# Third GRU stage of a four-part graph network: ScalarE's tanh moved ahead of its odd table copies, VectorE's three operations for the new state spread between its even copies

## The chip, the core and the metric

The kernel runs on one NeuronCore of a Trainium2 chip. TensorE (PE) multiplies and transposes into PSUM, a small memory of eight banks; VectorE (DVE), ScalarE (ACT) and GpSimd (POOL) do the rest; SyncE (SP) issues transfers. The five engines each have their own instruction stream and meet only through semaphores. The metric is the device time of one execution in microseconds. Before the change it is 6666.83 us, the median of three runs (6666.24 to 6672.35).

## The reference

The model takes 6250 nodes with 128 features and 100000 edges, and adds four blocks to `x`, each on `h = relu(layernorm(x))`: a weighted neighbour sum (L0), a gated graph network with three GRU layers (L1), a relational layer with 16 relations (L2) and a mean-aggregating layer (L3). What matters here is the third GRU layer of L1, and what L2 needs from the normalised sum of it:

```
for i in range(3):
    m = h @ conv_weight[i]
    agg = segment_sum(edge_weight[:, None] * m[src], dst)
    # _gru_cell(agg, h):
    r = sigmoid(i_r + h_r);  u = sigmoid(i_z + h_z)
    n = tanh(i_n + r * h_n)
    h = (1.0 - u) * n + u * h
x = x + h
h = relu(layernorm(x))
srcs_dense = einsum('nd,rdo->rno', h, w_rel)      # 16 relations: the table
srcs = alphas[rels] * srcs_dense[rels, src]
```

All arithmetic here is f32.

## The kernel before

The nodes are cut into 49 tiles of 128, and these into NG = 13 groups of four (the last has one tile). Each graph layer first runs a gather pass (GpSimd fetches rows by index, TensorE and VectorE sum them by destination), then a stage that goes through the groups. The first two GRU layers have a short stage. The third, with `ph = G2`, does more, because it also writes the table of L2: for every tile t a row block of 16 x 128 numbers per node, 2048 columns, made in four **parts** of 512 columns. A group has 16 parts, numbered 0 to 15 below: parts 0 to 3 are its first tile, 4 to 7 the second, 8 to 11 the third, 12 to 15 the fourth.

The stage is software-pipelined by the helper `unrolled`: in round s it runs each listed step on group s - lag, in the listed order. So in round s the GRU arithmetic is that of group s, the residual sum (`gru_x`) that of group s-1, the normalisation (`normalise`) that of group s-2, its transposed copy (`next_in`, `next_copy`) that of group s-3 and the table that of group s-4. There are 17 rounds. Rounds 0 to 3 have no table part, rounds 4 to 12 have both, rounds 13 to 16 have the table and no GRU.

Every engine has its own list, and runs it strictly in order:

- TensorE (rounds with both): transpose the new h back (`gru_back`), transpose the aggregate (`gru_in`), parts 0 to 3, the six gate matmuls (`gru_gates`), parts 4 to 9, `next_in`, parts 10 to 15. Even parts go to PSUM bank 6, odd ones to bank 7. A part waits until the previous part of its own bank has been copied out (`s_te`).
- VectorE copies the even parts out (`table_even`, line 1407), ScalarE the odd ones (`table_odd`, line 1755), each into one of two table buffers, `t_buf[t % 2]`. A tile's first copies wait until the store of the tile two before it has landed (`s_ts`).
- VectorE before: even parts 0, 2; `gru_x`; `gru_n` (lines 1381 and 1382, the argument of tanh); parts 4, 6, 8; `gru_h` (lines 1390 to 1392: `h - n`, times `z`, plus `n`); parts 10, 12, 14.
- ScalarE before: `copy_in`; parts 1, 3; the two sigmoids (`gates_rz`, lines 1728 and 1730); parts 5, 7, 9; tanh (`gate_n`, line 1734); `normalise` (line 1594, four instructions); `next_copy` (line 1747); parts 11, 13, 15.
- SyncE stores each finished tile (`table_out`, 1 MB, line 527), and between the second and the third tile of a group the normalised rows of group s-2 (`rows_out`, 256 KB, line 532).
- GpSimd computes the deviations for the normalisation (lines 592 and 594), and scatters 13 chunks per group for a later layer (line 601).

After the last round the gather pass of L2 starts, once every store has landed.

Of the kernel before, what the change touches and what calls it, by code (L numbers as in the profile page):

```python
# [5 lines left out]
ALU = mybir.AluOpType  # L6
# [94 lines left out]
def gnn_kernel(nc, a, out):  # L101
# [4 lines left out]
    with ExitStack() as ctx:  # L106
# [308 lines left out]
        def feat(g):  # L415
            return HT[:, bass.ds(g * GN * P, tiles(g) * P)]

        def of(t, g):
            return t[:, 0:tiles(g) * P]
# [544 lines left out]
        def _(dve):  # L964
# [377 lines left out]
            for l in range(LAYERS):  # L1342
                k = PASS_L1 + l
                if k == PASS_L1 + 1:
                    link(V.tensor_single_scalar(lo_i, pos[:], P - 1, ALU.bitwise_and))
                    V.tensor_copy(lo_f, lo_i)
                    link(V.tensor_single_scalar(pos[:], pos[:], 7, ALU.logical_shift_right))
                if k in PASS_ORDER:
                    link(V.tensor_copy(hi_f, pos[:]))
                    j = PASS_ORDER[k][0] * (TB // B4)  # L1350
                    if k == PASS_L1 + 1:
                        places(j, 0)
                        link.leave(1, link.k)
                lead_in(k, rel, w_l)
                dve.wait_ge(s_zero, 1 + NG * l)
                args = (HNA, D, rel, w_l, b_i)
                if k == PASS_PLACE:
                    gather_pass(k, 0, PLACE_AT, *args)
                    gather_pass(k, PLACE_AT, NRD, *args, place)
                    link.part(NRD - 1 - PLACE_AT, 8, 4)  # L1360
                else:
                    def order_and_relation(r, u, k=k):
                        order(PASS_ORDER[k][0] // 2 + r // HALF, r % HALF, u)
                        if k == PASS_L1 + 2:
                            relation(r, u)
                            if r == FEED and u == 0:

                                link(V.tensor_copy(src_f, ix_src[:, 0:ET]))
                                link(V.scalar_tensor_tensor(ix_t, src_f, float(R), rl[:], ALU.mult, ALU.add))
                                signal(s_ix)  # L1370

                    for r in range(NRD):
                        one_round(k, r, RD if r < NRD - 1 else RD - LEAD, *args, order_and_relation)
                    link.leave(1, link.k)
                ph = G0 + l

                def gru_n(i):
                    first.turn(i, 3)
                    dve.wait_ge(s_a3, b("a3", ph) + 3 * i + 2)
                    dve.wait_ge(s_a4, b("a4", ph) + 3 * i + 1)  # L1380
                    first(V.scalar_tensor_tensor(of(tS, i), bank(3, i), b_hh[:, 2:3], of(rS, i), ALU.add, ALU.mult))
                    V.tensor_tensor(of(tS, i), of(tS, i), bank(2, i), ALU.add).then_inc(s_a8, 1)

                def gru_h(i):
                    dve.wait_ge(s_a4, b("a4", ph) + 3 * i + 3)
                    dve.wait_ge(s_a5, b("a5", ph) + i)
                    if l < LAYERS - 1:
                        dve.wait_ge(s_a10, b("a10", ph) + i)
                    new = of(dS, i)
                    first(V.tensor_tensor(new, feat(i), of(nS, i), ALU.subtract))  # L1390
                    first(V.tensor_tensor(new, new, of(zS, i), ALU.mult))
                    V.tensor_tensor(new, new, of(nS, i), ALU.add).then_inc(s_a8, 1)

                def gru_x(i):
                    dve.wait_ge(s_a5, b("a5", ph) + i + 1)
                    last.turn(i, 1)
                    last(V.tensor_tensor(xg(i), xg(i), bank(5, i), ALU.add))
                    V.sem_inc(s_a7, 1)
                    norm_step(G2, i)

                def table_even(part):
                    def step(i):
                        for t, c in table_parts(i, *PARTS[part]):
                            if c % 2 == 0:
                                dve.wait_ge(s_tm, 4 * t + c + 1)
                                dve.wait_ge(s_ts[t % 2], 16 * (1 + t // 2))
                                V.tensor_copy(t_buf[t % 2][:, c * BANK:(c + 1) * BANK], ps[:, 6, :]).then_inc(s_te[1], 1)  # L1407
                    return step

                if l < LAYERS - 1:  # L1410
                    unrolled([(0, gru_n), (0, gru_h), (1, rows_copy(ph))])
                else:
                    unrolled([(4, table_even(0)), (1, gru_x), (0, gru_n), (4, table_even(1)), (0, gru_h),
                              (4, table_even(2))])
                    norm.leave(NG, 2)
                    last.leave(NG, 1)
                first.leave(NG, 3)
# [144 lines left out]
        def _(act):  # L1562
# [140 lines left out]
            for l in range(LAYERS):  # L1703
                ph = G0 + l
                if PASS_L1 + l == PASS_PLACE:

                    act.wait_ge(s_qrdy, 1)
                    act.dma_start(q_flat.rearrange("(b p h) -> p b h", p=TB, h=BLK), Q).then_inc(s_qst, 16)
                    act.wait_ge(s_qst, 16)
                    q_of = q_flat.rearrange("(j c) -> j c", c=PB * BLK)  # L1710
                    for j in range(PLACES):
                        if j >= 2:
                            act.wait_ge(s_pl, j - 1)
                        act.dma_start(Qb[:, j % 2, :], q_of[j:j + 1, :].broadcast_to((P, PB * BLK))) \
                            .then_inc(s_qld[j % 2], 16)
                elif PASS_L1 + l == PASS_L1 + 1:
                    with act.Fori(0, 2) as i:
                        for part in range(2):
                            order(i, part)
                elif PASS_L1 + l == PASS_L1 + 2:  # L1720
                    for v in range(*PASS_ORDER[PASS_L1 + l]):
                        order(v // 2, v % 2)

                def gates_rz(i):
                    act.wait_ge(s_a3, b("a3", ph) + 3 * i + 1)
                    if not (isinstance(i, int) and i == 0):
                        act.wait_ge(s_a8, b("a8", ph) + 2 * i)
                    A.activation(of(rS, i), bank(0, i), ACT.Sigmoid, bias=b_rz[:, 0:1]).then_inc(s_a4, 1)
                    act.wait_ge(s_a3, b("a3", ph) + 3 * i + 3)
                    A.activation(of(zS, i), bank(1, i), ACT.Sigmoid, bias=b_rz[:, 1:2]).then_inc(s_a4, 1)  # L1730

                def gate_n(i):
                    act.wait_ge(s_a8, b("a8", ph) + 2 * i + 1)
                    A.activation(of(nS, i), of(tS, i), ACT.Tanh, bias=b_ih[:, 2:3]).then_inc(s_a4, 1)

                def keep(i):
                    hold(s_a8, b("a8", ph) + 2 * i + 2)
                    A.copy(feat(i), of(dS, i)).then_inc(s_a10, 1)

                def hg_used(i):  # L1740
                    if not (isinstance(i, int) and i == 0):
                        act.wait_ge(s_a9, b("a9", G2) + i)
                    act.wait_ge(s_hst, 16 * (stores(G2) + i))

                def next_copy(i):
                    hold(s_a9, b("a9", G2) + i + 1)
                    A.copy(feat(i), bank(5, i)).then_inc(s_a10, 1)

                def table_odd(part):
                    def step(i):  # L1750
                        for t, c in table_parts(i, *PARTS[part]):
                            if c % 2 == 1:
                                act.wait_ge(s_tm, 4 * t + c + 1)
                                act.wait_ge(s_ts[t % 2], 16 * (1 + t // 2))
                                A.copy(t_buf[t % 2][:, c * BANK:(c + 1) * BANK], ps[:, 7, :]).then_inc(s_te[0], 1)
                    return step

                if l < LAYERS - 1:
                    unrolled([(0, copy_in(ph)), (1, keep), (0, gates_rz), (0, gate_n)])
                else:  # L1760
                    unrolled([(0, copy_in(ph)), (4, table_odd(0)), (0, gates_rz), (4, table_odd(1)), (0, gate_n),
                              (2, normalise(G2, into_hg, hg_used)), (3, next_copy), (4, table_odd(2))])
            act.wait_ge(s_att, 1)
            A.activation(alog[:, 1:2], alog[:, 0:1], ACT.Sigmoid, bias=ab2[:]).then_inc(s_att, 1)
# [47 lines left out]
```

## Time and profile before

| | |
|---|---|
| median of 3 runs | 6666.83 us |
| profiled execution, its own time | 6669.71 us |
| its span, first to last instruction | 6667.9 us |
| mean granted TensorE clock | 0.605 |
| busy over the span: PE, DVE, ACT, POOL | 50%, 56%, 13%, 72% |
| chain that ended last, by engine | POOL 45%, DMA 19%, issue 17%, PE 13%, DVE 4%, ACT 1% |
| table stores, each 1 MB | 49 |

The span of the third stage is a small part of the whole: its rounds lie between about 4258 and 4576 us. The shares over the whole span describe the gather passes, where GpSimd's issue of row gathers leads; what ends last in the stage has to be read from views that are limited to it. "PEclk" is the granted clock of TensorE as a share of 2.4 GHz. In the timelines, an instruction's start is given first, then its length, and behind it in brackets the idle time of its engine before it and what ended this.

### The profile page before, as it was taken

The numbers are of one execution on the slowest core, as the hardware profiler recorded it, in microseconds if no ns is written. First come the engines' busy times: TensorE is split into PE (matmuls) and PEld (weight loads), VectorE is DVE, ScalarE is ACT, GpSimd is POOL, SyncE is SP. The second block draws the span as 40 slices with busy tenths as digits, with TensorE's granted clock in tenths as the row PEclk, the third lists the DMA queues.
The fourth block names the chain that finished last, engine by engine and source line by source line (L and its number), as shares of the span: only waits on it lengthen the run. The fifth ranks groups of instructions, "written<-read, shape, count | busy, mean of one in ns | idle before, by whom it ended". The sixth has DMA issues, their size and how long they took to land.

```text
span 6667.9 us, 87916 instructions
## 1 busy us (share of the span) xinstructions
PE 3315.7 (50%) x13560; PEld 2689.4 (40%) x13561; DVE 3763.7 (56%) x13397; ACT 875.1 (13%) x2172; POOL 4813.1 (72%) x5075
## 2 busy tenths in 40 slices
PE   3444445444447455545755554596444444444444
PEld 3333334333334444544444443333333333333333
DVE  6666665666666656656566664444454445343334
ACT  1000002000002111111311110143333333000000
POOL 6777776777773777777777777665777775777775
PEclk5555556555557676676776665697555555555556
DMA  5333332333332222222122222244222222121112
GB/s 142 107 106 104 105 107 71 73 74 74 73 74 50 52 53 53 53 53 53 44 52 52 53 53 53 56 186 148 52 51 52 52 52 53 52 53 52 53 52 58
DMA packets 259678, 468.33 MB, mean 70 GB/s; under 512 B 91761, under 2 KB 164690, under 8 KB 253155
## 3 DMA queue, kind: packets, MB, share of 16 engines
q0 software_dynamic: 158800, 311.43, 19.2%
q10 hardware_dynamic: 35040, 73.87, 3.5%
q1 hardware_dynamic: 65587, 80.28, 3.4%
q8 instruction: 85, 1.39, 0.1%
q14 instruction: 166, 1.36, 0.1%
HBM read 389.97 MB, written 77.27 MB: 70 GB/s over the span
## 4 chain that ended last, share of the span: by engine, by line
POOL 45%; DMA 19%; issue 17%; PE 13%; DVE 4%; ACT 1%; DVEq 0%; POOLq 0%; SPq 0%; ACTq 0%
POOL G L577 44%; DMA G<-h_rows,ix_src 17%; PE ps L678 12%; DMA G<-t_rows,pos 1%; POOL by_src L601 1%; PE ps L737 0%; DVE HNA L1135 0%; DVE M L1115 0%; DMA t_rows<-G 0%; DVEq L1124 0%; DVE bst L1052 0%; DVE gate L1518 0%; ACT G L1772 0%; DVE X L1135 0%; ACT HNA L1594 0%
## 5 line engine op out<-in xcount | busy, mean ns | idle before, releaser
L577 POOL DMA_INDIRECT G<-h_rows,ix_src x3928 | 3751.6, 955 | 1313.8 <-issue 1052.6
L678 PE MATMUL ps<-G,M 128*128 x10000 | 2551.2, 420 | 3177.4 <-SPq L501 2372.0
L678 PEld LDWEIGHTS ps<-G,M 128*128 128x128 f32 x10000 | 2161.6, 308 | 3528.2 <-issue 3520.6
L1135 DVE TENSOR_TENSOR HNA<-HNA,ps 128x128 f32 (+1 forms) x3328 | 957.7, 288 | 1404.1 <-PE ps L678 1393.9
L1115 DVE TENSOR_SCALAR M<-irow,rel,w_l 128x128 f32<-128x128 f32 x3328 | 1199.4, 364 | 212.2 <-issue 206.3
L577 POOL DMA_INDIRECT G<-t_rows,pos x784 | 749.5, 956 | 265.6 <-issue 227.0
L1135 DVE TENSOR_TENSOR HTA<-HTA,ps 128x129 f32 x840 | 243.4, 290 | 545.9 <-PE ps L678 544.8
L1696 ACT ACTIVATE sorting<-sorting,pk 128x128 f32<-128x128 f32 x784 | 250.6, 390 | 1451.6 <-DVE sorting L1311 1449.1
L678 PE MATMUL ps<-sorting 128*128 128x128 f32 x1568 | 434.4, 374 | 0.9 <-ACT sorting L1696 0.7
L1772 ACT ACTIVATE G<-G,pk 128x128 f32<-128x128 f32 x784 | 314.7, 402 | 688.8 <-DMA G<-t_rows,pos 688.3
L1135 DVE TENSOR_TENSOR X<-X,ps 128x128 f32 x832 | 238.9, 287 | 229.2 <-PE ps L678 228.1
L678 PEld LDWEIGHTS ps<-sorting 128*128 128x128 f32 x1568 | 364.7, 286 | 2.5 <-issue 2.3
L1113 DVE TENSOR_SCALAR M<-irow,rel 128x128 f32<-128x128 f32 x832 | 255.8, 312 | 61.6 <-issue 61.5
L1113 DVE TENSOR_SCALAR M<-irow,hs_t 128x128 f32<-128x128 f32 x840 | 251.0, 300 | 67.9 <-issue 67.9
L601 POOL DMA_INDIRECT by_src<-chunks,cix x224 | 223.8, 999 | 73.7 <-issue 66.4
L678 PE MATMUL ps<-big,HTA 128*128 128x512 f32 x392 | 193.6, 629 | 18.0 <-DVE G L1407 17.9
L1669 ACT COPY gate<-ps 128x512 f32<-128x512 f32 (+1 forms) x39 | 21.6, 553 | 1257.5 <-PE ps L737 1257.5
L1594 ACT ACTIVATE HG<-X,nbias,rstd 128x128 f32<-128x128 f32 x74 | 30.7, 493 | 990.3 <-POOL nbias L594 990.3
L1665 ACT COPY gate<-ps 128x512 f32<-128x512 f32 (+1 forms) x26 | 14.9, 574 | 1020.8 <-PE ps L737 1020.8
L1311 DVE TENSOR_TENSOR sorting<-irow,gate 128x256 f32<-128x256 f32 x392 | 148.7, 421 | 0.3
L1311 DVE TENSOR_TENSOR sorting<-irow,hs_t 128x256 f32<-128x256 f32 x392 | 148.5, 420 | 0.0
L592 POOL TENSOR_TENSOR rstd<-var_e,mhalf 128x4 f32<-128x4 f32 (+1 forms) x52 | 52.5, 1009 | 127.2 <-DVE nmean L1059 126.7
(258 smaller groups left out, 2186.0 us busy)
## 6 DMA issues: line engine op xcount, KB each, us to landing
G<-h_rows,ix_src POOLq DMA_INDIRECT x3928, 2.5
t_rows<-G SPq DMA_DIRECT2D x49, 1024.0 KB, 3.9
HTA<-in_edge_attr_n ACTq DMA_DIRECT2D x50, 500.0 KB
HTA<-in_edge_attr ACTq DMA_DIRECT2D x50, 500.0 KB
sorting<-q_flat ACTq DMA_DIRECT2D x98, 196.0 KB, 3.3
G<-t_rows,pos POOLq DMA_INDIRECT x784, 2.5
h_rows<-HS SPq DMA_DIRECT2D x30, 256.0 KB
h_rows<-HNA SPq DMA_DIRECT2D x24, 256.0 KB
```

Of the source, the lines that this page charges most:

```text
L577: return nc.gpsimd.indirect_dma_start(to, None, table, bass.IndirectOffsetOnAxis(ap=ix, axis=0))
L592: nc.gpsimd.tensor_tensor(rstd[:, at], var_e[:, at], mhalf[:, 0:tiles(i)], ALU.pow).then_inc(s_rs, 1)
L601: nc.gpsimd.indirect_dma_start(by_src, bass.IndirectOffsetOnAxis(ap=cix[:, c:c + 1], axis=0), chunks[:, v, k * CH:(k + 1) * CH], None).the ...
L678: return nc.tensor.matmul(dst, lhsT, rhs, start=start, stop=stop, skip_group_check=True)
L1113: ins = V.tensor_scalar(M[:, slot, :], irow[:], at, None, ALU.is_equal)
L1115: ins = V.tensor_scalar(M[:, slot, :], irow[:], at, weight[:, bass.ds(s, 1)], ALU.is_equal, ALU.mult)
L1135: V.tensor_tensor(to, to, ps[:, u % SLOTS, 0:n], ALU.add).then_inc(s_add, 1)
L1311: ins = V.tensor_tensor(to[:, q, k:k + 2], row, lanes(t[:, bass.ds(j * B4 + k, 2)], P, P), ALU.is_equal)
L1594: ins = A.activation(dst(i, j), X[:, bass.ds(i * GN + j, 1), :].rearrange("p t d -> p (t d)"), ACT.Relu, bias=nbias[:, bass.ds(i * GN + j, ...
L1669: A.copy(of(aT, i), bank(4, i)).then_inc(s_a2, 1)
L1696: ins = A.mul(to, to, pk[:, bass.ds(j * B4 + k, 1)])
L1772: A.mul(G[:, u, 0:D], G[:, u, 0:D], a_l[:, bass.ds(i * RING + u, 1)]).then_inc(s_arr[PASS_L2], 1)
```

## The change

VectorE's `gru_h` is cut into three steps, one operation each, and its table copies are cut at other places, so that the even parts 4, 6 and 8 stand around them. ScalarE's `gate_n` is listed ahead of the odd parts 4 to 9 rather than behind them. TensorE's, SyncE's and GpSimd's lists are the same. In the first two GRU layers the split steps follow each other directly, as the operations did before.

```
-                    new = of(dS, i)
-                    first(V.tensor_tensor(new, feat(i), of(nS, i), ALU.subtract))
-                    first(V.tensor_tensor(new, new, of(zS, i), ALU.mult))
-                    V.tensor_tensor(new, new, of(nS, i), ALU.add).then_inc(s_a8, 1)
+                    first(V.tensor_tensor(of(dS, i), feat(i), of(nS, i), ALU.subtract))
+                def gru_h_mul(i):
+                    first(V.tensor_tensor(of(dS, i), of(dS, i), of(zS, i), ALU.mult))
+                def gru_h_add(i):
+                    V.tensor_tensor(of(dS, i), of(dS, i), of(nS, i), ALU.add).then_inc(s_a8, 1)
...
-                def table_even(part):
+                def table_even(c0, c1):
...
-                    unrolled([(0, gru_n), (0, gru_h), (1, rows_copy(ph))])
+                    unrolled([(0, gru_n), (0, gru_h), (0, gru_h_mul), (0, gru_h_add), (1, rows_copy(ph))])
                 else:
-                    unrolled([(4, table_even(0)), (1, gru_x), (0, gru_n), (4, table_even(1)), (0, gru_h),
-                              (4, table_even(2))])
+                    unrolled([(4, table_even(0, 4)), (1, gru_x), (0, gru_n), (4, table_even(4, 6)), (0, gru_h),
+                              (4, table_even(6, 8)), (0, gru_h_mul), (4, table_even(8, 10)), (0, gru_h_add),
+                              (4, table_even(10, 16))])
...
-                    unrolled([(0, copy_in(ph)), (4, table_odd(0)), (0, gates_rz), (4, table_odd(1)), (0, gate_n),
+                    unrolled([(0, copy_in(ph)), (4, table_odd(0)), (0, gates_rz), (0, gate_n), (4, table_odd(1)),
                               (2, normalise(G2, into_hg, hg_used)), (3, next_copy), (4, table_odd(2))])
```

## Rows read from the trace of the kernel before

**Rows 1.** Busy time by engine, granted clock, DMA share and GB/s, rounds 4 to 12.
```profile
4307.00:4500.00 193.00, 176.78 (x454) 76.44 (x455) 89.33 (x194) 78.13 (x147) 132.49 (x141) 0.96 0.49 183
```
**Rows 2.** Waits of 4310 to 4500: who for whom, total, times, longest.
```profile
PE ps L678 <- DVE G L1407: 15.4, 8, 1.9
```
**Rows 3.** Chain that ended last, round 4: start, length, what.
```profile
4323.78 0.73 ACT gate L1734
...
4326.60 0.69 DVE G L1407
...
4327.34 3.89 PE ps L678 x8
```
**Rows 4.** ScalarE's timeline, round 4.
```profile
4317.76 0.69 ACT L1730 ACTIVATE gate<-ps,b_rz 128x512 f32<-128x512 f32 x1 [1.89 <-PE ps L678]
4319.48 0.58 ACT L1755 COPY G<-ps 128x512 f32<-128x512 f32 x1 [1.03 <-PE ps L678]
4321.39 0.58 ACT L1755 COPY G<-ps 128x512 f32<-128x512 f32 x1 [1.32 <-PE ps L678]
4323.30 0.59 ACT L1755 COPY G<-ps 128x512 f32<-128x512 f32 x1 [1.32 <-PE ps L678]
```
**Rows 5.** VectorE's timeline, round 4 and the start of round 5.
```profile
4316.83 0.69 DVE L1382 TENSOR_TENSOR gate<-gate,ps 128x512 f32<-128x512 f32 x1
4318.62 0.69 DVE L1407 COPY G<-ps 128x512 f32<-128x512 f32 x1 [1.10 <-PE ps L678]
...
4322.44 0.69 DVE L1407 COPY G<-ps 128x512 f32<-128x512 f32 x1 [1.22 <-PE ps L678]
...
4328.50 0.69 DVE L1407 COPY G<-ps 128x512 f32<-128x512 f32 x1 [1.22 <-PE ps L678]
4330.41 0.69 DVE L1407 COPY G<-ps 128x512 f32<-128x512 f32 x1 [1.22 <-PE ps L678]
4333.01 0.69 DVE L1407 COPY G<-ps 128x512 f32<-128x512 f32 x1 [1.90 <-PE ps L678]
```
**Rows 6.** ScalarE's timeline, round 1 (no table): sigmoid, then tanh.
```profile
4280.60 0.69 ACT L1730 ACTIVATE gate<-ps,b_rz 128x512 f32<-128x512 f32 x1 [1.89 <-PE ps L678]
4281.19 0.71 ACT L1734 ACTIVATE gate<-gate,b_ih 128x512 f32<-128x512 f32 x1
```
**Rows 7.** ScalarE's timeline, round 14 (table, no GRU): parts 9 and 11.
```profile
4527.95 0.58 ACT L1755 COPY G<-ps 128x512 f32<-128x512 f32 x1 [1.32 <-PE ps L678]
...
4530.45 0.58 ACT L1755 COPY G<-ps 128x512 f32<-128x512 f32 x1
```
**Rows 8.** VectorE's timeline, round 14: parts 10, 12 and 14.
```profile
4529.25 0.69 DVE L1407 COPY G<-ps 128x512 f32<-128x512 f32 x1 [1.47 <-PE ps L678]
4531.16 0.69 DVE L1407 COPY G<-ps 128x512 f32<-128x512 f32 x1 [1.22 <-PE ps L678]
4533.10 0.69 DVE L1407 COPY G<-ps 128x512 f32<-128x512 f32 x1 [1.25 <-PE ps L678]
```
**Rows 9.** SyncE's DMA queue: the 256 KB stores of three rounds.
```profile
4326.06 0.39 SPq L532 DMA_DIRECT2D h_rows<-HG  x1
...
4349.23 0.39 SPq L532 DMA_DIRECT2D h_rows<-HG  x1
...
4373.88 0.39 SPq L532 DMA_DIRECT2D h_rows<-HG  x1
```
**Rows 10.** One microsecond at the head of a slower round, same columns as rows 1.
```profile
4352.00:4353.00 1.00, 1.00 (x3) 0.34 (x1) 0.69 (x1) 0.00 (x0) 0.69 (x2) 0.50 1.08 442
```
**Rows 11.** TensorE's timeline, round 12 (group of one tile): part 12.
```profile
4513.58 3.89 PE L678 MATMUL ps<-big,HTA 128*128 128x512 f32 x8 [0.42 <-DVE G L1407]
```
**Rows 12.** The table stores of 4310 to 4500, issue to landing.
```profile
DMA to landing us min/median/max: 3.8/3.9/6.1
```
**Rows 13.** Chain that ended last, from 4496 on: a store, and the stage's last.
```profile
4514.44 4.86 DMA t_rows<-G
...
4570.68 5.00 DMA t_rows<-G
```

More of the change, by code:

```diff
@@ L1399, in gru_x @@
                     norm_step(G2, i)
-                def table_even(part):
+                def table_even(c0, c1):
                     def step(i):
-                        for t, c in table_parts(i, *PARTS[part]):
+                        for t, c in table_parts(i, c0, c1):
                             if c % 2 == 0:
```

## The prediction

> **What bounds the kernel now.** I read the third stage by itself, because the shares over the whole span describe the gather passes. First the busy time of the stretch with both GRU and table: TensorE is busy 176.78 of 193 us, VectorE 89.33, ScalarE 78.13, and the DMA engines stand at 0.49 [rows 1]. So TensorE sets the pace, and the question is what its remaining idle time is. The waits answer it: 8 times TensorE waits for VectorE's even table copy, 15.4 us in all, 1.92 each [rows 2]. The chain of waits, followed in one round, shows why the copy is late: it goes from ScalarE's tanh at 4323.78 through VectorE's three operations for the new h to the copy of part 10 at 4326.60, and only then to TensorE's part 12 at 4327.34 [rows 3]. Part 10 itself had long been in PSUM; its copy was queued behind the three operations, and these behind a tanh that ScalarE had queued behind parts 5, 7 and 9 [rows 4].
>
> There is a second loss in the same rounds. The 256 KB stores mark the rounds: from one to the next it is 23.17 us and then 24.65 [rows 9]. This pattern repeats through rounds 4 to 11. In every second round the granted clock falls from 1.00 to 0.50 (2.4 to 1.2 GHz) for some three microseconds as TensorE resumes after its pause [rows 10], and this is where the 1.5 us more are. There are four such rounds.
>
> **The change, part by part.**
>
> *Is tanh ready early enough?* Its argument is complete when `gru_n` ends, at 4316.83 + 0.69 = 4317.52 [rows 5]. The second sigmoid starts at 4317.76 [rows 4]. Rounds 0 to 3 have the two functions back to back already, and tanh starts 0.59 after the sigmoid and takes 0.71 [rows 6]. So it would run from 4318.35 to 4319.06, or 4319.08 with the 0.73 of [rows 3]. What is queued behind it on ScalarE is the copy of part 5, which starts at 4319.48 [rows 4]: 0.4 to spare. No cost. TensorE's parts 4 to 9 and `next_in` stay where they are.
>
> *VectorE's three operations.* The three run from the end of tanh, 4323.78 + 0.73 = 4324.51, to the copy at 4326.60 [rows 3], about 0.7 each. The copies are 1.91 apart and take 0.69, which leaves 1.22 idle [rows 5]. The subtraction waits for tanh, with the copy of part 6 behind it: it would run from 4319.3, when the copy of part 4 (4318.62 + 0.69) is out, to 4320.0, and part 6's copy is due at 4320.53. The multiplication fits between parts 6 and 8 (4321.2 to 4321.9, part 8's copy at 4322.44), the addition between 8 and 10 (4323.1 to 4323.8). All three cost nothing, and the cover has 0.5 us or more each time. The new h is wanted by TensorE only in the next round.
>
> *What is then late?* Parts 10 to 15 without tanh and without the three operations are already in the trace: round 14 has the table and no GRU, with the same order on each engine. Count from the start of part 9's copy on ScalarE. In round 14 (4527.95) part 11's copy starts 2.50 later, part 12's 3.21 and part 14's 5.15 later [rows 7, 8]. In round 4 (4323.30) part 12's copy starts 5.20 later and part 14's 7.11 [rows 4, 5]. So the round loses 1.99 up to part 12 and, because `normalise` and `next_copy` now hold part 11's copy for a moment, 1.96 up to part 14 and from there on. Rounds of 23.17 become 21.21. Eight rounds give 8 x 1.96 = 15.7 us.
>
> *Round 12* has a group of one tile; its operations are short and TensorE idles 0.42 there [rows 11]. Afterwards it runs into a store that the chain shows from 4514.44 on [rows 13]; that store is issued as soon as ScalarE's part 11 is out, which comes about 0.3 earlier without tanh in front. I take 0.3 (0 to 0.5).
>
> *Clock.* Unchanged pauses would leave the four falls. But each fall follows a pause of 1.92, and after the change no pause longer than a few tenths is left in these rounds, just as in round 14. I take it that all four go: 4 x 1.5 = 6.0 us (0 to 6.0). The Trainium skill (TensorE: Matmul & The Clock Gate, the part on HAM oscillation) speaks against this: by its practical rule only gaps clearly longer than these bring the slow clock back, so the falls would not belong to the pause and would stay. The sum would then be 16.0. The trace has them right at the pause, so I go by the trace.
>
> *The table buffers.* This is what gets tight. A tile's first copy must find the store of the tile two before landed. Two places matter. (A) Part 7's copy ends at 4321.97, and part 12's comes at 4323.30 + 3.21 = 4326.51: 4.54 us for the store, where there were 6.53. (B) Part 11's copy would end at 4323.30 + 2.50 + 0.58 = 4326.38, and part 0 of the next group follows part 14 by 4333.01 - 4330.41 = 2.60 [rows 5], so it comes at 4331.05: 4.67 us. A store needs 3.9 in the median, 3.8 at least and 6.1 at most [rows 12]. I take the median, no cost. With the 4.86 of [rows 13] in both places it would be 0.32 + 0.19 = 0.5 a round, 4.1 in all; 6.1 is a rival below. The Trainium skill (DMA: Bandwidth & Descriptors, Anatomy of one DMA) gives about 2.0 us plus the bytes at 436 GB/s, an estimate of 4.4 for 1 MB, and 5.0 at (B), where 256 KB go ahead; by that rule (B) would wait 0.35 a round, 2.8 in all. The trace's median is lower, and is used.
>
> *Elsewhere.* The first two GRU layers keep their order, and so do rounds 0 to 3 and 13 to 16. SyncE's and GpSimd's lists are unmoved; the 256 KB store is only issued 0.6 earlier, with `normalise`. GpSimd's deviations come well ahead of their use in round 4, and are paced by VectorE from the middle of the stage on. The gathers of L2 wait for the last store (4570.68 + 5.00 [rows 13]), so what the stage saves reaches the end whole.
>
> **Sum.** 15.7 + 0.3 + 6.0 = 22.0 us. Against the profiled execution's own 6669.7 (span 6667.9) this is 6647.7. That execution lies 2.9 above the median of the three runs, so for the median I predict 6666.8 - 22.0 = 6644.8 us.
>
> **The rivals.**
>
> 1. *The clock still falls.* The pause goes but the four falls stay, because they come from something with the period of two rounds. For it: they come in every second round though every round has the same pause. Against: they start at the pause, and the table-only rounds have none with the same matmuls. 6666.8 - 16.0 = 6650.8.
>
> 2. *A store is the next wait.* Landing at 4.86 in both places: 22.0 - 4.1 = 17.9 saved, 6648.9. Against: round 14 runs with less time between stores than here.
>
> 3. *The change doesn't do what it says*: the addition or tanh slips behind the next copy, since every slot has only 0.4 to 0.6 to spare on ScalarE and VectorE, and the copy of part 10 is late again. Half of the pause left is 8 x 0.98 = 7.8 less and probably keeps the clock's falls: 6666.8 - 8.2 = 6658.6. With all of it left, 6666.8.
>
> 4. *Slower.* One mechanism: stores landing late at (A) and (B), for the DMA engines get the same megabytes in shorter rounds. It decides from the point at which the excess over 4.54 and 4.67 adds up to more than 1.96 a round, a landing of 5.6. At the slowest seen, 6.1 [rows 12], it is 1.56 + 1.43 - 1.96 = 1.0 longer each round, 8.2 us, with the falls of the clock kept: 6675; and with a fall in every round, 4 x 1.5 more, 6681. Against it: the DMA share is 0.49 [rows 1], and the median is far below.
>
> **How the numbers follow.** The forecast 0.71, rival 1 0.12, rival 2 0.08, rival 3 0.06, rival 4 0.03. The likeliest gives 6644.8; its own range is 6641 to 6649, from the 4 us by which rounds of waiting for a landing can differ and the spread of the runs. The range for 8 in 10 reaches over rivals 1 and 2: 6640 to 6655. About 0.2% (13.3 us) can be told from no change. Forecast, rivals 1 and 2 are beyond it, rival 1 narrowly: faster 0.88. Rival 3 and a part of 4 lie within it: same 0.10. Slower 0.02.
>
> **What would show it.** In the changed profile: TensorE's waits for the even copy of 1.9 us gone from rounds 4 to 11; tanh starting 0.6 after the second sigmoid; one VectorE operation after each of parts 4, 6 and 8; the 256 KB stores 21.2 us apart, all alike; a granted clock near 1.00 throughout; part 12's copy 3.2 after part 9's. I would be wrong if falls of the clock stay (rival 1), if SyncE's stores become what VectorE waits for at part 12 or part 0 (rivals 2 and 4), or if part 5's or part 10's copy is late (rival 3).

## The result, and the profile after

The changed kernel takes 6647.33 us, the median of 11 runs (6644.97 to 6653.55); the kernel before, timed beside it, 6669.23 (6666.24 to 6672.35). The ratio is 0.997, with a 95% interval of 0.9962 to 0.9977: 15 to 25 us faster. The profiled execution takes 6646.52 us, its span is 6644.7.

The waits of 4307 to 4500 (who for whom, total, times, longest) answer to [rows 2]. TensorE waits for the even copy three times instead of eight, 0.6 at most. Only one of the three lies in rounds 4 to 11 (0.54); the other two are in round 12, which this stretch now takes in (0.62, and 0.55 that the kernel before has there as well, at 4507). What VectorE waits for in its turn, three times, is now a store of the table.

```profile
DVE G L1410 <- DMA t_rows<-G: 6.3, 3, 2.6
...
PE ps L678 <- DVE G L1410: 1.7, 3, 0.6
```

SyncE's 256 KB stores mark the rounds, as in [rows 9]. They are 21.34 us apart, then 21.94, then 21.35, and so on to round 11, where 23.17 and 24.65 alternated:

```profile
4323.55 0.39 SPq L532 DMA_DIRECT2D h_rows<-HG  x1
...
4344.89 0.39 SPq L532 DMA_DIRECT2D h_rows<-HG  x1
...
4366.83 0.39 SPq L532 DMA_DIRECT2D h_rows<-HG  x1
...
4388.18 0.39 SPq L532 DMA_DIRECT2D h_rows<-HG  x1
```

The busy time and granted clock of rounds 4 to 11 answer to [rows 1] (same columns: PE, PEld, DVE, ACT, POOL, clock, DMA share, GB/s). TensorE is busy 169.46 of 170 us, and the clock's mean, which was 0.96 with falls at the heads of four rounds [rows 10], is 1.00:

```profile
4307.00:4477.00 170.00, 169.46 (x440) 71.13 (x440) 86.56 (x192) 76.84 (x143) 127.25 (x136) 1.00 0.54 203
```

ScalarE's timeline of round 4 answers to [rows 4]. The second sigmoid, tanh right behind it, the copies of parts 5, 7 and 9, the normalisation, and the copy of part 11:

```profile
4315.81 0.69 ACT L1735 ACTIVATE gate<-ps,b_rz 128x512 f32<-128x512 f32 x1 [1.89 <-PE ps L678]
4316.39 0.71 ACT L1739 ACTIVATE gate<-gate,b_ih 128x512 f32<-128x512 f32 x1
4317.52 0.59 ACT L1760 COPY G<-ps 128x512 f32<-128x512 f32 x1 [0.42 <-PE ps L678]
4319.43 0.58 ACT L1760 COPY G<-ps 128x512 f32<-128x512 f32 x1 [1.32 <-PE ps L678]
4321.39 0.58 ACT L1760 COPY G<-ps 128x512 f32<-128x512 f32 x1 [1.38 <-PE ps L678]
4321.88 1.65 ACT L1599 ACTIVATE HG<-X,nbias,rstd 128x128 f32<-128x128 f32 x4
...
4323.89 0.58 ACT L1760 COPY G<-ps 128x512 f32<-128x512 f32 x1
```

VectorE's timeline of the same round answers to [rows 5]: the copies of parts 4, 6, 8, 10, 12, 14 and of the next group's part 0, with the subtraction (now L1389), the multiplication (L1392) and the addition (L1395) in the gaps:

```profile
4316.67 0.69 DVE L1410 COPY G<-ps 128x512 f32<-128x512 f32 x1 [1.10 <-PE ps L678]
4317.27 0.68 DVE L1389 TENSOR_TENSOR gate<-HTA,gate 128x512 f32<-128x512 f32 x1
4318.63 0.69 DVE L1410 COPY G<-ps 128x512 f32<-128x512 f32 x1 [0.67 <-DVE gate L1389]
4319.24 0.68 DVE L1392 TENSOR_TENSOR gate<-gate 128x512 f32<-128x512 f32 x1
4320.59 0.69 DVE L1410 COPY G<-ps 128x512 f32<-128x512 f32 x1 [0.67 <-DVE gate L1392]
4321.20 0.68 DVE L1395 TENSOR_TENSOR gate<-gate 128x512 f32<-128x512 f32 x1
4322.69 0.69 DVE L1410 COPY G<-ps 128x512 f32<-128x512 f32 x1 [0.81 <-PE ps L678]
4324.60 0.69 DVE L1410 COPY G<-ps 128x512 f32<-128x512 f32 x1 [1.22 <-PE ps L678]
4326.55 0.69 DVE L1410 COPY G<-ps 128x512 f32<-128x512 f32 x1 [1.25 <-PE ps L678]
4329.22 0.69 DVE L1410 COPY G<-ps 128x512 f32<-128x512 f32 x1 [1.99 <-PE ps L678]
```

**Where the time went.** Between the two profiled spans lie 23.2 us (6667.9 - 6644.7). I take the stage from its first transpose to the first gather behind the last store, and split it by the starts of round 4 and by the 256 KB stores:

| stretch | before | after | saved |
|---|---|---|---|
| until the stage starts | 4261.77 | 4258.91 | 2.86 |
| rounds 0 to 3 | 46.08 | 46.99 | -0.91 |
| round 4, up to its store | 18.21 | 17.65 | 0.56 |
| seven rounds, store to store | 166.60 | 149.97 | 16.63 |
| from round 11's store to the first gather | 83.28 | 80.14 | 3.14 |
| the rest of the kernel | 2092.0 | 2091.0 | 0.9 |

The change touches only the third to the fifth line: 20.3 us. The first two and the last hold no changed order; profiling each kernel a second time moved them by similar amounts (the stage started at 4264.15 and 4259.77, rounds 0 to 3 took 47.01 and 46.16).

The 20.3 us add up from what the timelines show: eight rounds of 23.16 that became 21.34 (14.6), four falls of the clock (6.0), less two new waits behind a store (0.54 and 0.62), plus the 0.42 that TensorE idled in round 12 [rows 11] and some 0.56 of the 0.69 in round 13, behind the store of [rows 13] (its 20 matmul records there take 9.77 in one go, and 9.64 in the kernel with four buffers). That is 20.4.

### The profile page after: what moved, and what is told of

It reads as the page before. It is cut to its first block, busy times and chain, and to the rows that moved or that the text cites. A ratio compares the mean times of both kernels' runs of the same rounds, so it can differ in the third digit from the quotient of the medians.

```text
span 6644.7 us, 87916 instructions
## 1 busy us (share of the span) xinstructions
PE 3337.9 (50%) x13560; PEld 2713.6 (41%) x13561; DVE 3760.1 (57%) x13397; ACT 875.3 (13%) x2172; POOL 4811.2 (72%) x5075
## 4 chain that ended last, share of the span: by engine, by line
POOL 44%; DMA 22%; issue 17%; PE 12%; DVE 3%; ACT 1%; DVEq 0%; POOLq 0%; SPq 0%; ACTq 0%
POOL G L577 43%; DMA G<-h_rows,ix_src 20%; PE ps L678 12%; DMA G<-t_rows,pos 1%; POOL by_src L601 1%; PE ps L737 0%; DMA t_rows<-G 0%; DVE HNA L1135 0%; ACT G L1777 0%; DVE M L1115 0%; DVE bst L1052 0%; DVE HTA L1149 0%; DVE gate L1523 0%; DVE ew_r L1151 0%; DVE X L1135 0%
## 5 line engine op out<-in xcount | busy, mean ns | idle before, releaser
L1410 DVE COPY G<-ps 128x512 f32<-128x512 f32 x98 | 67.7, 691 | 114.3 <-PE ps L678 92.4
```

## The experiments

Each ran beside the kernel before on the same chip. Four of them (self-waits later, four buffers, pauses of 1.93 and 2.65) ran on another chip, where the kernel before took 6680.38, some 12 us more, so the ratio to before is what compares. One profile shows the stage to tenths of a microsecond, far finer than the medians, so the round length in it carries most verdicts. In the table "from round 4" is from the first transpose of round 4 to the first gather of the next pass. The column of falls counts those at part 12 in rounds 4 to 11.

| kernel | median us | ratio to before, 95% | round, us | falls at part 12, of 8 | from round 4 |
|---|---|---|---|---|---|
| before | 6669.23 | | 23.17, 24.65 | 4 | 268.09 |
| before, again | 6673.33 (one run) | | 23.15, 24.65 | 4 | 267.48 |
| changed | 6647.33 | 0.997 (0.9962 to 0.9977) | 21.34 | 0 | 247.76 |
| changed, again | 6648.87 | 0.997 (0.9959 to 0.9981) | 21.34 | 0 | 249.29 |
| tanh only | 6650.87 | 0.9971 (0.996 to 0.9983) | 21.65 | 0 | 249.53 |
| operations only | 6653.85 | 0.9979 (0.9969 to 0.9989) | 21.9 to 22.1 | 0 | 253.00 |
| block of three | 6655.44 | 0.998 (0.9971 to 0.999) | 22.02 | 0 | 252.91 |
| pause of 1.73 | 6660.93 | 0.999 (0.998 to 0.9999) | 23.02 | 0 | 261.39 |
| pause of 1.93 | 6679.0 | 1.0 (0.9991 to 1.0009) | 23.2, 24.7 | 3 | 265.89 |
| pause of 2.25 | 6669.41 | 1.0002 (0.9992 to 1.0012) | 23.54, 25.1 | 2 | 267.02 |
| pause of 2.65 | 6680.13 | 0.9999 (0.999 to 1.0008) | 23.94 | 0 | 267.48 |
| self-waits later | 6659.55 | 0.9967 (0.9955 to 0.9979) | 21.28 | 0 | 246.14 |
| four buffers | 6657.09 | 0.9966 (0.9952 to 0.9979) | 21.33 | 0 | 245.24 |
| both | 6643.81 | 0.9962 (0.9948 to 0.9975) | 21.28 | 0 | 246.32 |

### The two halves of the change, and the other place for the operations

**Tanh only.**

```
-  (4, table_even(4, 6)), (0, gru_h), (4, table_even(6, 8)), (0, gru_h_mul), (4, table_even(8, 10)), (0, gru_h_add),
+  (4, table_even(4, 10)), (0, gru_h), (0, gru_h_mul), (0, gru_h_add),
```

> ScalarE's half of the change alone: tanh ahead of the odd parts 4 to 9, VectorE's three operations together behind part 8 as before. Theory (both the late tanh and the block of three were in front of part 10's copy, and their costs overlap): the block starts at the end of part 8's copy instead of at tanh's end, 1.4 us earlier, so part 10's copy is late by only about 0.5 us; rounds of 21.8 instead of 23.17; the clock no longer falls, because the pause of TensorE is 0.5 us and not 1.9. Against before: 8 x 1.4 + 6 = 17 us faster, about 6652. Rival (the falls of the clock have the period of two rounds for another reason): four falls stay, 11 us faster, 6658. Rival (the three operations alone make the pause): rounds stay at 23.2.

Measured: rounds of 21.65 and no fall of the clock. In each of the eight rounds the pause is 0.42 instead of 1.92; the waits of this kernel, 4307 to 4500, hold these and the 0.55 of round 12:

```profile
PE ps L678 <- DVE G L1410: 3.9, 9, 0.5
```

Moving tanh alone does nearly all: 1.5 of the 1.8 us that a round gains, and all four falls. In the whole time it can't be told from the full change (0.9971 and 0.997).

**Operations only.**

```
-  ScalarE:  (0, gates_rz), (0, gate_n), (4, table_odd(1)),
+  ScalarE:  (0, gates_rz), (4, table_odd(1)), (0, gate_n),
-  VectorE:  (4, table_even(4, 6)), (0, gru_h), (4, table_even(6, 8)), (0, gru_h_mul), (4, table_even(8, 10)),
-            (0, gru_h_add), (4, table_even(10, 16))
+  VectorE:  (4, table_even(4, 10)), (0, gru_h), (4, table_even(10, 12)), (0, gru_h_mul), (4, table_even(12, 14)),
+            (0, gru_h_add), (4, table_even(14, 16))
```

> VectorE's half alone, as far as it can go with tanh left behind part 9: the subtraction behind part 8's copy, the multiplication behind part 10's, the addition behind part 12's. Theory: only the subtraction is left between tanh and part 10's copy, so that copy is about 0.6 us late instead of 2.0; ScalarE still has tanh ahead of the normalisation and part 11, which holds part 13 by some tenths. Rounds of 21.7 to 22.0, no falls of the clock: about 16 us faster than before, 6653. Rival (tanh's place is what matters): rounds stay near 23.2 with falls.

Measured: rounds of 21.9 (three of the seven are 22.0 to 22.1), no falls. The theory holds, with up to 0.1 more than it allowed. So either half alone removes most of the pause, since both stood in the same chain [rows 3]; their gains do not add up. (With tanh left behind part 9, no operation can stand ahead of part 6's copy: VectorE would wait there for a tanh that ScalarE reaches only after part 9, which TensorE makes only after VectorE has copied part 6, and nothing would go on. Ahead of part 8's copy it could stand, but would hold that copy until after part 9 and tanh. This is read from the lists and wasn't run.)

**Block of three.**

```
-  (4, table_even(4, 6)), (0, gru_h), (4, table_even(6, 8)), (0, gru_h_mul), (4, table_even(8, 10)), (0, gru_h_add),
-  (4, table_even(10, 16))
+  (4, table_even(4, 6)), (0, gru_h), (0, gru_h_mul), (0, gru_h_add), (4, table_even(6, 16))
```

> The changed kernel with VectorE's three operations in one block between the copies of parts 4 and 6. Theory (each gap between two even copies has room for one operation of 0.69, not for three): the block takes 2.1 us of a gap of 1.2, part 6's copy is about 0.8 us late, part 8's and 10's keep that lag; rounds of 22.1, 8 x 0.8 = 6 us slower than the changed kernel, 6653, no falls of the clock. Rival (TensorE has slack here, a late part 6 is absorbed by the bank in between): rounds stay at 21.3, 6647.

Measured: 22.02 (four rounds of 22.0, the others up to 22.56), no falls, 0.7 a round over the changed kernel. A late part 6 is not absorbed: TensorE has no slack between two parts of a bank. With tanh early, all three operations in the first gap are worse than all three behind part 8 (22.02 against 21.65), and one in each gap is best (21.34). The gap behind part 8 is the wider one, because `next_in` stands there in TensorE's list: in the changed kernel the copies of parts 8 and 10 are 2.10 apart, those of parts 10 and 12 are 1.91. TensorE idles 0.67 behind the block in the first gap, and 0.42 behind the block of the kernel with tanh only; the remaining 0.1 of the difference isn't traced.

### The clock

**Pause of 1.73.**

```
+  def pause(i):
+      if i >= 4:
+          extra.turn(i - 4, 4)
+          for n in (tiles(i) * P,) * 3 + (tiles(i) * P * 5 // 8,):
+              extra(V.tensor_tensor(tS[:, 0:n], nS[:, 0:n], zS[:, 0:n], ALU.add))
...
-  (0, gru_h_add), (4, table_even(10, 16))
+  (0, gru_h_add), (0, pause), (4, table_even(10, 16))
```

> The changed kernel with the pause put back by other means: in rounds 4 to 12 VectorE does four extra additions on a spent buffer (three of 512 columns, one of 320, 2.7 us in all) between the addition of the new h and part 10's copy. 0.8 us of it are covered, TensorE should pause 1.9 us before part 12. Theory (the clock falls because TensorE pauses): rounds alternate between 23.2 and 24.7 again, with the granted clock at 0.50 at the head of every second one; back to before's time, 6667 to 6670. Rival (the falls belonged to the old order of the engines, or to the length of the kernel): rounds of 23.2 all alike, some 15.5 us slower than the changed kernel, 6663.

Measured: a pause of 1.73 in each of eight rounds, rounds of 23.02 all alike, no fall behind a pause. One of the eight, in TensorE's timeline:

```profile
4350.22 3.89 PE L679 MATMUL ps<-big,HTA 128*128 128x512 f32 x8 [1.73 <-DVE G L1418]
```

It costs 8 x 1.68 = 13.4 us in rounds; the medians of this and the changed kernel, though not timed side by side, lie 13.6 apart. That is what the rival said, so I tried the same pause at three other lengths, by the widths and the number of the extra additions (4 of 512 columns; 5 of 512; 4 of 512 and one of 128).

> As e3_pause, with four extra additions of 512 columns: a pause of 1.9 us instead of 1.72. Theory (the falls of the clock do come from the pause, and 1.72 was too short for them): rounds alternate between 23.2 and 24.7, with four falls to 0.50, time back to 6667 to 6670. Rival (the falls come from something else in the order of before): rounds of 23.2 all alike at 1.00, about 6663.

> As e3_pause, with five extra additions: a pause of 2.6 us. Theory (the pause is the cause): falls to 0.50 at the head of at least every second round, maybe more often than at 1.9; with one in every second round 6647 + 8 x 2.6 + 6 = 6674, with one in every round 6680. Rival (something else in the order of before): no falls, 6668.

> As e3_pause, with a pause of 2.26 us. With 1.93 three of eight pauses were followed by a fall of the clock, with 2.65 none of eight, and these eight lay at equal distances of 23.95. Theory (a fall needs a pause of some length and also its place in time; with 2.65 all eight had the same unlucky or lucky place): rounds of 23.6, and some but not all of the eight pauses are followed by a fall, 3 to 6. Rival (pauses near 1.9 are special, longer ones don't matter): none.

> The kernel before, profiled a second time. Theory (the pauses of 1.92 cause the falls, and which of them do depends on their place in time): again several falls at the head of rounds 4 to 11, two to four of them, perhaps in other rounds. Rival (the four falls of the first trace were an accident of that execution): none.

Measured: the second profile of the kernel before has the four falls in the same rounds. At 1.93 three of eight pauses are followed by one (I expected four), at 2.25 two of eight (I expected three to six), at 2.65 none (I expected at least every second). TensorE's timeline shows a fall as parts 12 to 15 taking 5.4 instead of 3.89. Five neighbouring rounds of the kernel with 1.93:

```profile
4327.94 3.89 PE L679 MATMUL ps<-big,HTA 128*128 128x512 f32 x8 [1.93 <-DVE G L1418]
...
4351.16 5.40 PE L679 MATMUL ps<-big,HTA 128*128 128x512 f32 x8 [1.93 <-DVE G L1418]
...
4375.89 3.89 PE L679 MATMUL ps<-big,HTA 128*128 128x512 f32 x8 [1.93 <-DVE G L1418]
...
4399.11 5.43 PE L679 MATMUL ps<-big,HTA 128*128 128x512 f32 x8 [1.93 <-DVE G L1418]
...
4423.86 3.89 PE L679 MATMUL ps<-big,HTA 128*128 128x512 f32 x8 [1.93 <-DVE G L1418]
```

Three of the kernel with 2.25:

```profile
4347.13 3.89 PE L679 MATMUL ps<-big,HTA 128*128 128x512 f32 x8 [2.25 <-DVE G L1418]
4370.67 5.48 PE L679 MATMUL ps<-big,HTA 128*128 128x512 f32 x8 [2.25 <-DVE G L1418]
4395.80 3.89 PE L679 MATMUL ps<-big,HTA 128*128 128x512 f32 x8 [2.26 <-DVE G L1418]
```

And two of the kernel with 2.65, whose eight pauses come at equal distances of 23.94:

```profile
4332.56 3.89 PE L679 MATMUL ps<-big,HTA 128*128 128x512 f32 x8 [2.65 <-DVE G L1418]
4356.50 3.89 PE L679 MATMUL ps<-big,HTA 128*128 128x512 f32 x8 [2.65 <-DVE G L1418]
```

What is shown: putting the pause back into the new order brings the falls back (1.93 and 2.25), and at part 12 of rounds 4 to 11 there is none in a kernel whose pauses are 1.73 or shorter. So the falls belonged to the pause and not to the old order. What is not as I thought: the pause's length alone doesn't decide. Pauses of one length, in one execution, sometimes cost a fall and sometimes not, and the longest, 2.65, cost none.

The stage has another pause that says the same. Ahead of round 4 TensorE waits 3.13 to 3.17 us for the last operation of the new h, in all fourteen profiles, having run at full clock before. In twelve it resumes at full clock, in two at half (the pause of 1.73 and the kernel with both small edits), which made round 4 some 1.6 us longer there. The changed kernel and the one with both edits, first transposes of round 4:

```profile
4305.90 0.66 PE L737 MATMUL ps<-ident,gate 128*128 128x128 f32 x4 [3.15 <-DVE gate L1395]
...
4302.97 1.11 PE L737 MATMUL ps<-ident,gate 128*128 128x128 f32 x4 [3.13 <-DVE gate L1404]
```

That the place in time is what differs is an inference. So is that the eight pauses of 2.65 all had a harmless place, being equally far apart; the eight of 1.73 were equally far apart as well (23.02), so that 1.73 is too short for a fall isn't shown either. No other distance was tried at either length.

### The two small losses that are left

**Self-waits later.** `first(...)` makes VectorE wait for the end of the operation it has just issued. Here the wait stands ahead of the next operation instead:

```
-  first(V.tensor_tensor(of(dS, i), feat(i), of(nS, i), ALU.subtract))
+  first.mark(V.tensor_tensor(of(dS, i), feat(i), of(nS, i), ALU.subtract))      # increments, no wait
   def gru_h_mul(i):
+      first.settle()                                                            # the wait
...
   def gru_h_add(i):
+      first.settle()
```

> The changed kernel, where VectorE waits for the end of its own subtraction and multiplication right behind each, ahead of the copies of parts 6 and 8; here it waits only where the next of the three operations needs the result, behind those copies. In the changed trace these copies come 1.96 us apart where all others come 1.91 apart. Theory (the self-wait between operation and copy costs the 0.05): the copies of parts 4, 6, 8 and 10 come 1.91 apart, rounds of 21.2 instead of 21.34, 8 x 0.14 = 1 us in all, too little for the times to tell, but plain in the trace. Rival (an operation in the gap costs it in itself, by its reads or its issue): still 1.96 and 21.34.

Measured: the copies come 1.91 apart again, in the timeline of VectorE for parts 4 to 8 of round 5:

```profile
4341.44 0.69 DVE L1419 COPY G<-ps 128x512 f32<-128x512 f32 x1 [1.10 <-PE ps L678]
4342.05 0.68 DVE L1396 TENSOR_TENSOR gate<-HTA,gate 128x512 f32<-128x512 f32 x1
4343.35 0.69 DVE L1419 COPY G<-ps 128x512 f32<-128x512 f32 x1 [0.62 <-PE ps L678]
4343.96 0.68 DVE L1400 TENSOR_TENSOR gate<-gate 128x512 f32<-128x512 f32 x1
4345.26 0.69 DVE L1419 COPY G<-ps 128x512 f32<-128x512 f32 x1 [0.62 <-PE ps L678]
```

The cause is the self-wait, and the rival falls, but the size was half of what I wrote: rounds of 21.28 (one of 21.67, behind a late store), 0.06 less and not 0.14. Parts 6 and 8 come 0.10 earlier, but part 10's copy then follows part 8's by 2.16 instead of 2.10.

**Four buffers.**

```
-  t_buf = [g_flat[:, q * R * D:(q + 1) * R * D] for q in range(2)]
+  t_buf = [g_flat[:, q * R * D:(q + 1) * R * D] for q in range(4)]
...
-  wait_ge(s_ts[t % 2], 16 * (1 + t // 2))
+  wait_ge(s_ts[t % 4], 16 * (1 + t // 4))
```

The copies, the stores and the waits ahead of the next pass are indexed in the same way.

> The changed kernel with four table buffers instead of two, in memory of the gathered rows that is free in this stage. Theory (a few stores land later than the 4.5 us that the shorter rounds leave, and TensorE then waits): no wait for a landing is left in rounds 4 to 16; the waits of 0.6 us in round 5 to 6 and in round 11, and those of the table-only rounds go, 2 to 3 us of the stage. About 6645. Rival (the waits only move, to the last store): the stage ends no earlier, 6647.

Measured: no wait of VectorE or ScalarE for a landing is left in rounds 4 to 16, all rounds are 21.33 or 21.34, and the stretch from round 4 on is 245.24 against 247.76 and 249.29 in the two profiles of the changed kernel. The rival falls: the end moves with it. The times can't tell this from the changed kernel.

**Both, beside the changed kernel again.**

> The changed kernel with both small edits: the self-waits behind the next copy (rounds of 21.28 were seen with it) and four table buffers (no wait for a landing was seen with them). They touch different waits, so they should add up: rounds of 21.28, all alike, and a stage about 2.5 us shorter than the changed kernel's, ratio to before about 0.9965 where the changed kernel has 0.997. Rival (earlier stores only pile up before the end): the stage is as long as with four buffers alone, 292.5 us from its first transpose to the first gather behind it.

> The changed kernel once more, on the chip of this call, as the measure for the kernel with both edits: ratio to before 0.9965 to 0.997; no fall of the clock in rounds 4 to 11, rounds of 21.34 except where a store lands late.

Measured: rounds of 21.27 to 21.29, no wait for a landing up to the last store, and 6643.81 (6642.72 to 6645.79) against 6648.87 (6647.3 to 6653.19) for the changed kernel beside it. It is the fastest of all, though the intervals of the ratios (0.9948 to 0.9975 and 0.9959 to 0.9981) overlap. Against the changed kernel's two profiles it saves 1.4 and 3.0 us from round 4 on, although its round 4 began at the lower clock and took 22.95 instead of 21.34. Without these 1.6 us the stretch would be 244.7, 0.5 less than with four buffers alone, which is what eight rounds of 0.06 give: the two edits add up, as far as one profile each can say.

## Why the prediction was right, step by step

Forecast 6644.8 for the median and 22.0 us saved; measured 6647.33 and 21.9 against the kernel before, timed beside it. That the two savings agree so closely is partly chance: in the profiles the touched stretches give 20.3 us (and 18.2 between the two second profiles), where I had 22.0. The 1.7 that is missing is 1.0 in the round length and the rest, net, in waits for stores.

*Tanh ready early.* Right: it starts 0.58 after the second sigmoid, and part 5's copy starts 0.42 after tanh has ended, on time.

*One operation in each gap at no cost.* Right in the mechanism, with a small cost: the copies of parts 6 and 8 come 1.96 apart instead of 1.91. It is the self-wait, as the kernel with later self-waits showed. The block of three shows what the gap can't hold.

*Round length.* Forecast 21.21, measured 21.34. About 0.06 of the 0.13 is the self-wait. The other part lies between part 14's copy and the next part 0's: 2.67 in the changed kernel, 2.60 before. I had carried the lag of part 11's copy (0.03) only up to part 14 [rows 8]; TensorE's part 15 still waits for ScalarE's, and part 15's copy comes 0.94 behind part 14's where it came 0.86 behind before.

*Clock.* The term was right: four falls gone, and 24.65 and 23.17 both became one length. By the Trainium skill's rule on gaps (TensorE: Matmul & The Clock Gate, the part on HAM oscillation), gaps as short as these cost no clock. That is not borne out: the falls came with pauses of 1.92, 1.93 and 2.25, in four profiles, and went with them. My own step, that each pause of this length is enough and a longer one more so, was too simple.

*The table buffers.* This is the term that was put too low. I took the median landing and no cost. The chain of waits of the changed kernel has a store in it twice up to the first parts of round 12, both at (B). From the issue of that store, (B) leaves 4.7 us to the copy of part 0, where it left 5.65 before; these two landed after 5.25 and 5.00:

```profile
4345.83 5.25 DMA t_rows<-G
...
4474.47 5.00 DMA t_rows<-G
```

TensorE idles 0.54 and 0.62 us behind them. All 49 table stores of the changed kernel:

```profile
DMA to landing us min/median/max: 3.8/4.0/5.5
```

So the median over all stores hardly moved, and single late stores cost: the one round of 21.94 in the changed kernel, and 0.65, 0.86 and 0.29 of idle time in three rounds of its second profile. What the median hides shows when each store is read by itself, for rounds 4 to 11. At (A) every landing took 3.9, in both profiles. At (B), right behind the 256 KB store, they took 3.9 in the kernel before (once 4.3), and in the changed kernel 4.0, 5.2, 4.2, 4.1, 4.3, 4.0, 4.6 and 5.0. The table store now follows the 256 KB one after 0.95 us and not after 1.3; whether this is the cause wasn't tried. Landings of 5.1 to 5.5 also came elsewhere, where there was time for them. I should have taken the landing of each place, and not one median for both.

Four buffers remove these waits, 2.5 to 4 us by the profiles; 0.89 of it, in a round with only the table, the kernel before has too. Rival 2 had this mechanism, though in every round and with 4.1 us; it came in single rounds. The Trainium skill (DMA: Bandwidth & Descriptors, Anatomy of one DMA) gives an estimate of 5.0 at (B), which would be every round too. Its fit is stated for transfers that GpSimd issues, while SyncE issues these, and six of the eight landings at (B) were 4.6 or less.

*Round 12.* The idle time of 0.42 ahead of part 12 [rows 11] is gone. The store behind it landed after 4.05 instead of the 4.86 of [rows 13], so most of the 0.69 that TensorE idled there went as well. What the earlier part 11 was worth by itself isn't separable from that.

*Rivals 3 and 4.* Neither happened. No copy of parts 5 or 10 is late. Rival 4 would have decided with landings of 5.6 at both places in every round: at (A) they stayed at 3.9, and at (B) the latest of both profiles was 5.57, in a single round.

## What to carry to other kernels

When one engine is busy over 90% of a stage and waits at the same place in each round, follow the chain back from that wait to the first instruction that was ready earlier than its turn: here a tanh queued behind three copies that had nothing to do with it. Of the two edits that shorten one chain, the first takes most of the gain; price the second against what the first leaves. Once the pause is gone, look for what was covered by it: a double buffer that left some 5.6 us for a store of 4 us leaves 4.7, too little for the late ones.

A wait for the end of an operation is best put ahead of the instruction that needs it, not behind the operation; here it is worth 0.06 us a round.

A late transfer costs only at the place that waits for it. Size a buffer by the landings at that place, not by the median of all.

## What the runs showed of the hardware

- A pause of TensorE of 1.9 to 2.3 us, between stretches of uninterrupted matmuls, can be followed by more than three microseconds at 1.2 GHz instead of 2.4 (granted clock 0.50 from 4351 to 4354 in the kernel before), at 1.5 us of lost time. In four profiles with such pauses 13 of 32 were, none of 8 at 1.73, and none of 8 at 2.65; the last two kinds came at equal distances. Of fourteen pauses of 3.13 to 3.17 ahead of round 4, two were. So a longer pause was not a more dangerous one here; the pauses themselves are what to remove.
- In the kernel before, the falls stood in the same four rounds in two profiled executions, 47.8 us apart (23.17 + 24.65).
- Landings of one and the same 1 MB store, in one stage, ranged from 3.8 to 6.1 us in the kernel before, and to 5.5 and 6.7 in the two profiles of the changed one, around medians of 3.9 to 4.1.
- VectorE's wait for its own previous operation delayed the copy behind it by 0.05 us, even though the operation had ended 0.6 us before the copy's data was there.
